# Graph attention on one core: counting without the projections, one-hots of ranking on ScalarE, masks of equal nodes on VectorE

## The chip, the cores and the metric

The kernel runs on one core of one Trainium2 chip. The time is that of one launch in device microseconds, from the first to the last instruction with what lies around them; a median of three runs is given. A profiled execution gives the trace.

## The reference

A layer of graph attention with 6250 nodes of 128 features, 8 heads and 106250 edges (a `src` and a `dst` node and 128 features each); the edges come sorted by `dst`, and the attention is grouped by `src`, in whose order they do not come.

```python
q, k, v = x @ q_w.T + q_b, x @ k_w.T + k_b, x @ v_w.T + v_b      # as (n, 8, 16)
scores = einsum('ehd,ehd->eh', q[src], k[dst]) / sqrt(16) + edge @ eb_w.T + eb_b
attn = softmax of scores over the edges of one src node
out = segment_sum(attn[..., None] * v[dst], src).reshape(n, 128) @ out_w.T + out_b
result = layernorm(x + out)
```

## The kernel before

The kernel sorts the edges by `src` and then works on tiles of 128 sorted edges. Engines run programs that are written out by hand, in order, and wait on semaphores; between the stages all engines meet. Nodes are cut into 50 buckets of 127. For each edge `hi` is its bucket and `lo` its place in the bucket plus one. Edges lie in 832 tiles of 128, and 8 tiles are one step: 104 steps.

`constants` loads the indices, works out `hi` and `lo` on VectorE, keeps three words per edge in `meta`, and clears `acc`, the sums of the last stages, on GpSimd (L181). The cast L203 is VectorE's first.

`prepare` does two things. It counts the edges of each node: VectorE makes one-hots of `lo` (L308) and of `hi` (L309) for the 8 tiles of a step, two steps of buffers deep, and TensorE adds the product of both for each tile (L411) into one table `cnt_ps`. Beside that it projects x, five buckets at a time: load, transpose, copy by ScalarE, products with the weights, biases added by VectorE (`q_out`, `kv_out`), k and v stored to `kv_rows` from ScalarE's queue, and q split on GpSimd into three bf16 parts that add up to it (`q3`). GpSimd also fills two tables in memory with blanks.

`tables` turns the counts into the first slot of each node in the sorted order.

`rank` finds each edge's slot and scatters its record. Per step, VectorE makes one-hots of `lo` (L612) and `hi` (L613), TensorE turns the first (L711) and ScalarE copies the turned ones to `hot_lo_t` (L806). `count_up` (L734 to L737) builds the table of next free slots for each of the 8 tiles in PSUM, ScalarE keeps it as `next_a` (L823) and VectorE the rest as `next_r` (L844). `same` (L749) multiplies the turned one-hots with themselves, which is 1 where two edges of a tile have one node, and VectorE keeps the part before each edge as `before` (L841). TensorE turns the edges' features (L722), ScalarE copies them (L814), TensorE makes the biases of the scores (L762, L764), ScalarE copies them (L827), and `slots` (L776 to L778, L781) brings slots and biases together. VectorE's `pick` (L864 to L870) and `place` (L876 to L887) make row numbers, and GpSimd issues one indirect DMA per tile, 8 in a step (L695), which writes 128 records of 64 bytes to `sorted_records`. A record buffer is written again four steps later, so `pick` waits for the scatters of four steps ago:

```python
dve.wait_ge(slots_ready, s + 1)
if not until(k, v, 4):
    dve.wait_ge(scattered[v], 16 * G * k)
```

`attend` gathers k and v of the sorted edges by indirect DMAs on GpSimd (L1032) and makes the attention; its ScalarE lines L1159 (Square with a bias read from SBUF) and L1168 (Relu), its VectorE line L1239 and, in `finish`, L1648 are read below for their prices. `merge` and `finish` end the layer.

## Time and profile before

| | |
|---|---|
| median of 3 runs | 2736.54 us (2733.38 to 2736.88) |
| profiled execution | 2731.93 us, its span 2730.2 us |
| busy over the span | PE 73%, DVE 65%, ACT 38%, POOL 70% |
| 33 to 227 us (counting and projections) | of 194 us: PE 166.1, DVE 138.5, ACT 8.0, POOL 56.8 |
| 240 to 1365 us (`rank`) | of 1125 us: PE 824.0, DVE 588.2, ACT 303.1, POOL 849.0; granted clock 0.82 |
| 1390 to 2590 us (`attend`) | of 1200 us: PE 957.3, DVE 925.9, ACT 686.3, POOL 885.8; granted clock 0.72 |

PE is TensorE, DVE VectorE, ACT ScalarE, POOL GpSimd, SP the engine that issues most DMAs. Lnnn is a line of the kernel. Busy time counts instructions on an engine and not its waits; a granted clock of 1.00 is TensorE's upper level.

### The profile page before, as it was taken

Reading aid. Unit: us, or ns where it says so; the run is one execution under the profiler, and the core shown is the slowest. Engines: PE = TensorE matmul, PEld = TensorE weight load, DVE = VectorE, ACT = ScalarE, POOL = GpSimd, SP = SyncE. Lnnn points to the kernel's source line nnn. Section 1 sums busy time; section 2 is a strip of 40 time slices with the busy share of each in tenths; the row PEclk is TensorE's granted clock in tenths of the full one; section 3 lists DMA queues with packets and bytes.
Section 4 is the critical chain, followed back from the end, with each engine's and each line's share of the span. In section 5 each row is a group of like instructions: output and inputs, shape, how many; then the busy total and the mean of one; then the engine's idle time right before and its main releaser. Section 6 shows DMA issues by size and latency. Waiting matters only on the chain. (4 is left out here: it accounts for less than half of the span.)

```text
span 2730.2 us, 55353 instructions
## 1 busy us (share of the span) xinstructions
PE 2004.8 (73%) x15474; PEld 1604.7 (59%) x15475; DVE 1770.7 (65%) x4796; ACT 1031.6 (38%) x2145; POOL 1897.7 (70%) x1841
## 2 busy tenths in 40 slices
PE   4887877777777777777337888887788888888315
PEld 3775755555556556555226776666676776766314
DVE  6776655554555555545227878778778788787766
ACT  0001322222222222222025556565565565665204
POOL 4222777777777777777767777777777777777345
PEclk9999888888888888888656778667777777787555
DMA  4212212211212212122024444444444444446403
GB/s 190 65 47 65 77 52 54 58 52 52 60 52 56 56 52 58 54 53 57 7 64 108 108 108 109 109 108 109 108 109 109 109 110 109 108 109 98 65 21 97
DMA packets 143801, 218.08 MB, mean 80 GB/s; under 512 B 40177, under 2 KB 100511, under 8 KB 143485
## 3 DMA queue, kind: packets, MB, share of 16 engines
q0 software_dynamic: 70528, 133.75, 20.0%
q1 hardware_dynamic: 60203, 74.08, 9.7%
q10 hardware_dynamic: 13018, 9.60, 1.4%
q8 instruction: 27, 0.44, 0.1%
q14 instruction: 25, 0.20, 0.0%
HBM read 188.81 MB, written 28.48 MB: 80 GB/s over the span
## 5 line engine op out<-in xcount | busy, mean ns | idle before, releaser
L695 POOL DMA_INDIRECT sorted_records<-rank_record,rank_row x832 | 864.4, 1039 | 282.5 <-issue 253.3
L1032 POOL DMA_INDIRECT attend_kv<-kv_rows,attend_rec x880 | 864.9, 983 | 280.6 <-issue 267.7
L1093 PE MATMUL attend_sum_ps<-attend_wv,attend_hot 128*128 128x136 f32 x1760 | 388.9, 406 | 81.8 <-ACT attend_piece L1199 45.1
L1093 PEld LDWEIGHTS attend_sum_ps<-attend_wv,attend_hot 128*128 128x128 f32 x1760 | 363.3, 303 | 96.4 <-issue 96.2
L1061 PE MATMUL attend_q_ps<-q,attend_hot_t 128*128 x2640 | 356.5, 247 | 70.2 <-DVE attend_prod L1248 59.9
L1061 PEld LDWEIGHTS attend_q_ps<-q,attend_hot_t 128*128 128x128 bf16 x2640 | 256.1, 100 | 166.3 <-issue 93.8
L864 DVE COPY rank_record<-meta 128x24 int32 (+1 forms) x104 | 19.6, 188 | 497.3 <-DMA sorted_records<-rank_record,rank_row 493.0
L1248 DVE TENSOR_TENSOR attend_prod<-attend_q_ps,attend_kv 128x512 f32<-128x512 f32 x220 | 142.2, 688 | 236.9 <-DMA attend_kv<-kv_rows,attend_rec 236.9
L1176 ACT CAST attend_hot<-attend_hot_b 128x1024 f32<-128x1024 bf16 x110 | 222.1, 2020 | 95.4 <-DVE attend_hot_b L1305 87.9
L1239 DVE TENSOR_TENSOR acc<-attend_sum_ps,acc 128x136 f32 x880 | 219.3, 295 | 5.5 <-PE attend_sum_ps L1093 2.8
L806 ACT COPY rank_hot_lo_t<-rank_turn_ps 128x1024 bf16<-128x1024 bf16 x104 | 105.2, 1012 | 284.3 <-PE rank_turn_ps L711 235.7
L764 PE MATMUL rank_bias_ps<-rank_edges_t,w_eb 128*64 128x128 f32 x1664 | 205.3, 277 | 0.0
L764 PEld LDWEIGHTS rank_bias_ps<-rank_edges_t,w_eb 128*64 128x64 f32 x1664 | 180.2, 138 | 19.1 <-issue 19.1
L1047 PE MATMUL attend_lo_ps<-identb,attend_row_b 128*128 128x128 bf16 x880 | 109.0, 262 | 110.8 <-ACT attend_row_b L1147 56.4
L734 PE MATMUL rank_next_ps<-rank_next_a,identb 128*128 128x468 bf16 x104 | 52.2, 502 | 158.9 <-DVE rank_next_r L844 158.9
L823 ACT CAST rank_next_a<-rank_next_ps 128x468 bf16<-128x468 f32 x104 | 57.0, 548 | 279.0 <-PE rank_next_ps L737 277.2
L737 PEld LDWEIGHTS rank_next_ps<-rank_hot_hi,rank_hot_lo 128*128 128x128 bf16 x832 | 109.0, 134 | 85.6 <-issue 57.1
L737 PE MATMUL rank_next_ps<-rank_hot_hi,rank_hot_lo 128*128 128x416 bf16 (+3 forms) x832 | 158.8, 360 | 0.0
L1047 PEld LDWEIGHTS attend_lo_ps<-identb,attend_row_b 128*128 128x128 bf16 x880 | 75.6, 118 | 134.3 <-issue 68.8
L1159 ACT ACTIVATE attend_off<-attend_lo_ps,attend_neg_row 128x512 bf16<-128x512 f32 x220 | 148.9, 677 | 8.9 <-PE attend_lo_ps L1047 8.9
L1183 ACT ACTIVATE attend_wv<-attend_score 128x64 f32<-128x64 f32 x110 | 28.2, 256 | 310.9 <-DVE attend_score L1261 310.9
L776 PE MATMUL rank_slot_ps<-rank_next_a,rank_hot_lo_t 128*128 128x52 bf16 x832 | 77.9, 188 | 89.8 <-DVE rank_picked L867 88.5
(263 smaller groups left out, 4173.9 us busy)
## 6 DMA issues: line engine op xcount, KB each, us to landing
rank_edges<-in_edge_attr SPq DMA_DIRECT2D x103, 512.0 KB
attend_kv<-kv_rows,attend_rec POOLq DMA_INDIRECT x880
sorted_records<-rank_record,rank_row POOLq DMA_INDIRECT x832
sorted_records<-prepare_blank POOLq DMA_DIRECT2D x8, 888.0 KB, 12.0
attend_rec<-sorted_records SPq DMA_DIRECT2D x110, 64.0 KB
merge_rows<-prepare_zero POOLq DMA_DIRECT2D x2, 1800.0 KB, 24.3
kv_rows<-prepare_kv_out ACTq DMA_DIRECT2D x9, 320.0 KB
finish_add<-merge_rows SPq DMA_DIRECT2D x1, 2880.0 KB, 15.1
```

The source lines that it names most:

```text
L695: pool.indirect_dma_start(rec_dram[:, :], bass.IndirectOffsetOnAxis(ap=row[:, v, t:t + 1], axis=0), record[:, v, t, :], None).then_inc(sca ...
L737: mm = pe.matmul(table[:, t + 1:, :], hot_lo[:, v, t, :], bcast(hot_hi[:, v, t, :], 1, G - t), start=False, stop=(t == G - 1))
L764: mm = pe.matmul(o, c["w_eb"][:, t, :], edges_t[:, u, t, :], start=False, stop=(t == G - 1))
L806: act.copy(hot_lo_t[:, v], turn_ps[:]).then_inc(lo_kept, 1)
L1032: pool.indirect_dma_start(kv[:, v, t, :], None, kv_dram[:, :], bass.IndirectOffsetOnAxis(ap=rec[:, v, t, H + 2:H + 3], axis=0)).then_inc(k ...
L1047: mm = pe.matmul(lo_ps[:, t, :], row_b[:, v, 4 * q + t:4 * q + t + 1].broadcast_to([P, P]), c["identb"][:], start=True, stop=True)
L1061: mm = pe.matmul(q_ps[:, q, t, :], hot_t[:, u, 4 * q + t, :], q3[:, ds(bucket[4 * q + t], 1), part, :], start=(part == 0), stop=(part == 2))
L1093: mm = pe.matmul(sum_ps[:, bank, i * W:(i + 1) * W], hot[:, u, t, :], wv[:, v % 4, t, :], start=True, stop=True)
L1159: act.activation(off2[:, q], lo_ps[:], ACT.Square, bias=neg_row[:, 0:1]).then_inc(squared, 1)
L1176: act.copy(hot[:, u], hot_b[:].rearrange("p n t -> p t n")).then_inc(hot_ready, 1)
L1239: dve.tensor_tensor(a, sum_ps[:, b, i * W:(i + 1) * W], a, ALU.add).then_inc(summed, 1)
L1248: dve.tensor_tensor(prod[:, q], q_ps[:, q], kv[:, v, 4 * q:4 * q + 4, 0:D], ALU.mult).then_inc(prod_ready, 1)
```

## The change

Counting loses the projections and gets rings of eight steps; for three steps in eight the one-hots of `lo` come from ScalarE as max(0, 1 - (column - lo)^2) in two instructions, Square and Relu. `acc` is cleared by ScalarE. TensorE turns `lo` once (seven transposes) and the keys go to memory by tiles (`lo_dram`). In `rank` each step loads its 1024 keys repeated on all partitions (`lo_rows`); ScalarE makes both one-hots, `hot_lo` from the column numbers and `hot_lo_t` from `lo_rows`; VectorE makes `before` from `lo_rows`, eight instructions a step; TensorE's turns and `same` go. The projections move into `rank`, one bucket in two steps: load, transpose in the even step, copy and products in the odd one, biases, the split of q on ScalarE and VectorE, the store of k and v on SP's queue. Some semaphores are shared, and the loops by fours end four steps earlier.

```diff
@@ constants
-            pool.memset(acc[:], 0.0)
...
+        @block.scalar
+        def _(act):
+            act.wait_ge(filled, 4)
+            for m in range(2):
+                act.activation(acc[:, m].rearrange("p b w -> p (b w)"), c["ones"][:, 0:1].broadcast_to([P, B * W]),
+                               ACT.Identity, scale=0.0)
...
+            act.copy(r["meta"][:, :, 0], src_c[:])
+            act.copy(r["meta"][:, :, 2], dst_c[:])
...
+            dve.tensor_copy(r["lof"][:], low[:])
@@ prepare
+    R = 8
+    ours = [v for v in range(R) if v not in (1, 4, 6)]
+    theirs = [1, 4, 6]
...
+                for t in range(G):
+                    ins = act.activation(off2[:, i, t, :], c["iota_r"][:], ACT.Square,
+                                         bias=r["lof"][:, ds((R * k + v) * G + t, 1)], scale=-1.0)
+                ins.then_inc(squared, 1)
...
+                act.activation(hot_of[:, i], off2[:, i], ACT.Relu, bias=1.0, scale=-1.0).then_inc(hot_of_ready, 1)
...
+            act.wait_ge(lo_turned, 1)
+            act.copy(lo_cols[:, 0:full, :], lo_ps[:, 0:full, :])
+            act.copy(lo_cols[0:left, full, :], lo_ps[0:left, full, :]).then_inc(lo_kept, 1)
+            in_rounds(act, step, SI // R, len(theirs))
...
+                    dve.wait_ge(hot_used, R * (k - 1) + v + 1)
+                if v in ours:
+                    dve.tensor_tensor(hot_lo[:, ours.index(v)], c["iota_g"][:], bcast(r["lo"][:, at], 1, P), ALU.is_equal)
@@ rank, SP
+            def load_lo(k, v):
+                s = 4 * k + v
+                if not until(k, v, 4):
+                    sp.wait_ge(squared_t, s - 3)
+                    sp.sem_inc(c["carrier"], 1)
+                    sp.wait_ge(before_ready, s - 3)
...
+                rows = lo_dram[ds(s * G, G), :].rearrange("(a t) e -> a (t e)", a=1)
+                sp.dma_start(lo_rows[:, v].rearrange("p t e -> p (t e)"), rows.broadcast_to([P, G * P])).then_inc(lo_in[v], 16)
@@ rank, TensorE
+            def turn_x(k, v):
+                b, i = bucket(k, v), v // 2
+                pe.wait_ge(x_in[i], 32 * (k + 1))
+                if not until(k, v, 2):
+                    pe.wait_ge(q_added, b)
+                pe.transpose(project_ps[:, 0:P], x_rows[:, i, :], c["ident"][:]).then_inc(x_turned, 1)
+
+            def project(k, v):
+                pe.wait_ge(x_kept, bucket(k, v) + 1)
+                pe.matmul(project_ps[:, P:P + 2 * D], x_t[:], c["w_kvq"][:, 0:2 * D], start=True, stop=True)
+                pe.matmul(project_ps[:, P + 2 * D:], x_t[:], c["w_kvq"][:, 2 * D:], start=True, stop=True).then_inc(projected, 1)
+
             def step(k, v):
-                if not last(k, v):
-                    turn_lo(*ahead(k, v))
                 count_up(k, v)
-                same(k, v)
                 if not last(k, v):
                     turn_edges(*ahead(k, v))
                 biases(k, v)
                 if not until(k, v, 1):
                     slots(*behind(k, v))
+                if among(bucket(k, v)):
+                    if v % 2 == 0:
+                        turn_x(k, v)
+                    else:
+                        project(k, v)
@@ rank, ScalarE
+                for t in range(G):
+                    ins = act.activation(off2[:, t, :], c["iota_r"][:], ACT.Square, bias=r["lof"][:, ds(s * G + t, 1)], scale=-1.0)
+                ins.then_inc(squared, 1)
+                act.wait_ge(lo_in[v], 16 * (k + 1))
+                act.activation(off2_t[:], lo_rows[:, v], ACT.Square, bias=c["neg_row"][:, 0:1]).then_inc(squared_t, 1)
...
+                act.activation(hot_lo[:, u], off2[:], ACT.Relu, bias=1.0, scale=-1.0).then_inc(lo_ready, 1)
...
+                act.activation(hot_lo_t[:, v], off2_t[:], ACT.Relu, bias=1.0, scale=-1.0).then_inc(lo_kept, 1)
...
+            def keep_x(k, v):
+                b = bucket(k, v)
+                act.wait_ge(x_turned, b + 1)
+                if not until(k, v, 2):
+                    act.wait_ge(projected, b)
+                act.copy(x_t[:], project_ps[:, 0:P]).then_inc(x_kept, 1)
@@ rank, VectorE
-                for q in range(2):
-                    dve.wait_ge(same_ready, 2 * s + q + 1)
-                    dve.tensor_tensor(before[:, u, 4 * q:4 * q + 4, :], same_ps[:, q], bcast(c["below"][:], 1, 4),
-                                      ALU.mult).then_inc(before_ready, 1)
+                dve.wait_ge(lo_in[v], 16 * (k + 1))
+                if not until(k, v, 2):
+                    dve.wait_ge(slots_ready, s - 1)
+                for t in range(G):
+                    ins = dve.scalar_tensor_tensor(before[:, u, t, :], lo_rows[:, v, t, :], r["lof"][:, ds(s * G + t, 1)],
+                                                   c["below"][:], ALU.is_equal, ALU.mult)
+                ins.then_inc(before_ready, 1)
```

On ScalarE, one step of `rank` was these four rows (`rank_` stands before the names of the stage's tiles; in brackets the semaphores waited for):

```order
L806 COPY rank_hot_lo_t<-rank_turn_ps 128x1024 [waits rank_slots_ready,rank_lo_turned]
L823 CAST rank_next_a<-rank_next_ps 128x468 [waits rank_slots_ready,rank_next_ready]
L814 COPY rank_edges_t<-rank_edge_ps 128x512 [waits rank_bias_ready,rank_edges_turned] x2
L827 COPY rank_bias_t<-rank_bias_ps 64x128 [waits rank_bias_ready]
L806 COPY rank_hot_lo_t<-rank_turn_ps 128x1024 [waits rank_slots_ready,rank_lo_turned]
```

An odd step is now this, ending where the next step begins:

```order
L826 CAST rank_next_a<-rank_next_ps 128x468 [waits rank_slots_ready,rank_next_ready]
L804 COPY rank_edges_t<-rank_edge_ps 128x512 [waits rank_bias_ready,rank_edges_turned] x2
L830 COPY rank_bias_t<-rank_bias_ps 64x128 [waits rank_bias_ready]
L785 ACTIVATE rank_off<-iota_r,lof 128x128 [waits rank_lo_kept]
L785 ACTIVATE rank_off<-iota_r,lof 128x128 x7
L788 ACTIVATE rank_off_t<-rank_lo_rows,neg_row 128x1024 [waits rank_lo_in3]
L792 ACTIVATE rank_hot_lo<-rank_off 128x1024 [waits rank_next_ready,rank_squared]
L796 ACTIVATE rank_hot_lo_t<-rank_off_t 128x1024 [waits rank_slots_ready,rank_squared_t]
L811 COPY rank_x_t<-rank_project_ps 128x128 [waits rank_projected,rank_x_turned]
L815 CAST q<-rank_q_out 128x128 [waits rank_q_added]
L819 CAST q<-rank_q_left 128x128 [waits rank_q_rest]
```

The copy of turned one-hots (L806) gave way to eleven instructions between `bias_t` and the next `next_a`, and the copy of x and two parts of q stand behind them in odd steps.

On TensorE, at the end of a step of `rank` (L781 is the last product of `slots`), before:

```order
L781 MATMUL rank_slot_ps<-ident,rank_bias_t 128x64 [waits rank_bias_t_kept]
L707 REGISTER_ALU
L711 MATMUL rank_turn_ps<-identb,rank_hot_lo 128x128 [waits rank_lo_kept,rank_hot_ready]
L711 MATMUL rank_turn_ps<-identb,rank_hot_lo 128x128 x7
L734 MATMUL rank_next_ps<-rank_next_a,identb 128x468 [waits rank_next_r_kept]
```

and now, at the end of an odd step (L527 is the loop's end):

```order
L746 MATMUL rank_slot_ps<-ident,rank_bias_t 128x64 [waits rank_bias_t_kept]
L757 MATMUL rank_project_ps<-w_kvq,rank_x_t 128x256 [waits rank_x_kept]
L758 MATMUL rank_project_ps<-w_kvq,rank_x_t 128x128
L527 REGISTER_ALU
L527 COMPARE_AND_BRANCH
L710 MATMUL rank_next_ps<-rank_next_a,identb 128x468 [waits rank_lo_ready,rank_hot_ready,rank_next_r_kept]
```

The products of x, which wait for ScalarE's copy of it, stand between `slots` and the next `count_up`, where the turns of one-hots stood.

On VectorE, from `place` to the next `pick` in a step of `rank`, before:

```order
L887 TENSOR_TENSOR rank_row<-rank_within,rank_group 128x8 [waits rank_joined]
L841 TENSOR_TENSOR rank_before<-rank_same_ps,below 128x512 [waits rank_same_ready] x2
L844 TENSOR_TENSOR rank_next_r<-rank_next_ps,rank_next_a 128x468 [waits rank_next_a_kept]
L612 TENSOR_TENSOR rank_hot_lo<-iota_r,lo 128x1024 [waits rank_next_ready]
L864 COPY rank_record<-meta 128x8x3 [waits rank_scattered1,rank_slots_ready]
```

and now, in an even step:

```order
L897 TENSOR_TENSOR rank_row<-rank_within,rank_group 128x8 [waits rank_bits_ready]
L857 SCALAR_TENSOR_TENSOR rank_before<-rank_lo_rows,lof,below 128x128 [waits rank_slots_ready,rank_lo_in2]
L857 SCALAR_TENSOR_TENSOR rank_before<-rank_lo_rows,lof,below 128x128 x7
L861 TENSOR_TENSOR rank_next_r<-rank_next_ps,rank_next_a 128x468 [waits rank_next_a_kept]
L904 TENSOR_TENSOR q<-rank_q_left,q 128x128 [waits rank_q_part1]
L910 TENSOR_TENSOR rank_q_left<-rank_q_out,q 128x128 [waits rank_q_part0]
L916 TENSOR_TENSOR rank_kv_out<-rank_project_ps,b_rows 128x256 [waits rank_kv_stored0,rank_projected]
L917 TENSOR_TENSOR rank_q_out<-rank_project_ps,b_rows 128x128
L874 COPY rank_record<-meta 128x8x3 [waits rank_scattered1,rank_slots_ready]
```

Eight masks that read SBUF alone stand where two read PSUM, L612 is gone, and four operations on a bucket of x stand before the next `pick`.

## Rows read from the trace of the kernel before

**Rows 1.** Timeline, ends of counting, `tables`, `rank`: start, duration, engine, [idle before].

```profile
32.88 0.69 DVE L308 TENSOR_TENSOR prepare_hot_lo<-iota_g,lo 128x1024 bf16<-128x1024 bf16 x1 [0.30 <-PEq L243]
...
229.97 0.22 PE L449 MATMUL prepare_cnt_ps<-prepare_zerob 128*128 128x52 bf16 x1
...
237.22 0.42 PE L584 MATMUL tables_tot_ps<-cnt,ones 128*128 128x52 f32 x1 [7.02 <-PEq L330]
...
246.11 1.22 DVE L612 TENSOR_TENSOR rank_hot_lo<-iota_r,lo 128x1024 bf16<-128x1024 bf16 x1 [0.54 <-PEq L524]
```

**Rows 2.** List of lines: busy us, mean ns, idle before and releasers.

```profile
L695 POOL DMA_INDIRECT sorted_records<-rank_record,rank_row x832 | 864.4, 1039 | 282.5 <-issue 253.3 <-DVE rank_row L887 29.2
```

**Rows 3.** Timeline of `rank`, scatters (POOL) and VectorE in one step.

```profile
805.17 0.63 DVE L844 TENSOR_TENSOR rank_next_r<-rank_next_ps,rank_next_a 128x468 bf16<-128x468 f32 x1
805.20 0.97 POOL L695 DMA_INDIRECT sorted_records<-rank_record,rank_row  x1 [0.30 <-issue]
805.73 1.21 DVE L612 TENSOR_TENSOR rank_hot_lo<-iota_r,lo 128x1024 bf16<-128x1024 bf16 x1
...
806.48 1.31 POOL L695 DMA_INDIRECT sorted_records<-rank_record,rank_row  x1 [0.30 <-issue]
...
811.68 0.18 DVE L864 COPY rank_record<-meta 128x24 int32 x1 [4.74 <-DMA sorted_records<-rank_record,rank_row]
```

**Rows 4.** Timeline of `constants`, GpSimd's clearing of `acc` and VectorE's first cast.

```profile
4.54 11.42 POOL L181 MEMSET acc<- 128x13600 f32 x1
...
5.75 10.65 DVE L203 CAST constants_srcf<-constants_src_c 128x832 f32<-128x832 int32 x1 [5.61 <-DMA constants_dst_c<-in_dst]
```

**Rows 5.** List of lines by form, counting.

```profile
L411 PE MATMUL prepare_cnt_ps<-prepare_hot_hi,prepare_hot_lo 128*128 128x52 bf16 x832 | 95.4, 283 | 23.1 <-DVE prepare_hot_hi L309 14.7 <-ACT prepare_x_t L464 8.3
...
L308 DVE TENSOR_TENSOR prepare_hot_lo<-iota_g,lo 128x1024 bf16<-128x1024 bf16 x104 | 81.0, 779 | 56.0 <-PE prepare_cnt_ps L411 55.7 <-PEq L243 0.3
...
L309 DVE TENSOR_TENSOR prepare_hot_hi<-iota_g,hi 128x416 bf16<-128x416 bf16 x104 | 53.7, 516 | 0.0
```

**Rows 6.** Timeline, ScalarE, in `rank`, `attend` and `finish`.

```profile
814.73 1.01 ACT L806 COPY rank_hot_lo_t<-rank_turn_ps 128x1024 bf16<-128x1024 bf16 x1 [2.11 <-PE rank_turn_ps L711]
...
820.07 1.07 ACT L814 COPY rank_edges_t<-rank_edge_ps 128x512 f32<-128x512 f32 x2 [0.51 <-PE rank_edge_ps L722]
...
1907.87 0.69 ACT L1159 ACTIVATE attend_off<-attend_lo_ps,attend_neg_row 128x512 bf16<-128x512 f32 x1
1908.45 1.14 ACT L1168 ACTIVATE attend_hot_t<-attend_off 128x512 bf16<-128x512 bf16 x2
...
2701.40 2.03 ACT L1648 ACTIVATE finish_y<-finish_res,finish_offset,finish_scale 128x128 f32<-128x128 f32 x5 [0.72 <-DVE finish_offset L1706]
```

**Rows 7.** Timeline, GpSimd, the first scatter.

```profile
267.40 1.07 POOL L695 DMA_INDIRECT sorted_records<-rank_record,rank_row  x1 [29.17 <-DVE rank_row L887]
```

**Rows 8.** Timeline, TensorE, one step of `rank`.

```profile
816.38 0.57 PE L734 MATMUL rank_next_ps<-rank_next_a,identb 128*128 128x468 bf16 x1 [1.76 <-DVE rank_next_r L844]
...
817.14 1.77 PE L737 MATMUL rank_next_ps<-rank_hot_hi,rank_hot_lo 128*128 128x416 bf16 x8
...
819.42 1.04 PE L722 MATMUL rank_edge_ps<-ident,rank_edges 128*128 128x128 f32 x8
...
820.75 1.96 PE L764 MATMUL rank_bias_ps<-rank_edges_t,w_eb 128*64 128x128 f32 x16
```

**Rows 9.** Timeline, VectorE, in `attend`.

```profile
1907.47 1.52 DVE L1239 TENSOR_TENSOR acc<-attend_sum_ps,acc 128x136 f32 x6
```

**Rows 10.** Timeline of counting, VectorE and GpSimd.

```profile
60.80 0.68 DVE L308 TENSOR_TENSOR prepare_hot_lo<-iota_g,lo 128x1024 bf16<-128x1024 bf16 x1
60.83 1.91 POOL L400 TENSOR_TENSOR q<-prepare_q_left,q 128x640 bf16<-128x640 f32 x1 [0.18 <-POOL q L397]
...
61.41 1.57 DVE L309 TENSOR_TENSOR prepare_hot_hi<-iota_g,hi 128x416 bf16<-128x416 bf16 x1
```

**Rows 11.** Windows: busy us per engine, granted clock, DMA share, GB/s.

```profile
816.30:818.00 1.70, 1.62 (x5) 0.73 (x6) 1.16 (x2) 0.00 (x0) 1.40 (x2) 0.50 0.02 5
```

More of the change, by code:

```diff
@@ L452, in _ @@
         def _(act):
-            def store(k, u):
-                act.wait_ge(kv_added, 2 * k + u + 1)
-                for p, rows, j in bucket_rows(kv_dram, 2 * k + u, end(k, u)):
-                    act.dma_start(rows, kv_out[p, u, j, :]).then_inc(kv_stored[u], 16)
-            def step(k, u):
-                s = 2 * k + u
-                act.wait_ge(x_turned, s + 1)
-                if not start(k, u):
-                    act.wait_ge(kv_ready, s)
-                act.copy(x_t[:], turn_ps[:, 0:FB, :]).then_inc(x_kept, 1)
-                if not start(k, u):
-                    store(k - 1 if u == 0 else k, 1 - u)
@@ L592, in _, with in_fours @@
             mm.then_inc(summed, 1)
-def in_fours(eng, step, steps):
-    whole = (steps - 4) // 4
+def in_fours(eng, step, steps, spare=4):
+    whole = (steps - spare) // 4
     for k in range(2):
@@ L628, in rank @@
     last = lambda k, v: fixed(k) and 4 * k + v == SI - 1
+    bucket = lambda k, v: 2 * k + v // 2
+    among = lambda b: not isinstance(b, int) or 0 <= b < B
     with ExitStack() as ctx:
@@ L827, in step @@
                 act.copy(bias_t[:, u, :], bias_ps[0:GH, 0:P]).then_inc(bias_t_kept, 1)
+                if not (last(k, v) or last(*ahead(k, v))):
+                    lo_hots(*ahead(*ahead(k, v)))
+                if v % 2 == 1:
+                    b = bucket(k, v)
+                    if among(b):
+                        keep_x(k, v)
+                    if among(b - 1):
+                        part0(b - 1, (v // 2 + 1) % 2)
+                    if among(b - 2):
+                        part1(b - 2, v // 2)
             act.wait_ge(table_ready, 1)
-            keep_lo(0, 0)
+            lo_hots(0, 0)
+            lo_hots(0, 1)
             keep_edges(0, 0)
-            in_fours(act, step, SI)
+            in_fours(act, step, SI, 8)
         @block.vector
@@ L891, in step @@
                 more = not (last(k, v) or last(*ahead(k, v)))
-                if more:
-                    next_lo(*two)
                 if until(k, v, 2):
```

383 lines of the change are left out of this document (182 added, 201 removed).

## The prediction, made before the changed kernel ran

> **What bounds the kernel now.** I read the stages first. Counting (`prepare`) runs from 32.9 to 230.2 us, `tables` from 237.2, `rank` from 246.1 [rows 1]. In `rank` the list of lines has one group that fills the stage: the 832 scatters on GpSimd, 864.4 us busy and 253.3 us of gaps between them that wait for nothing, together 1117.7 us; GpSimd waited for a row number once, 29.2 us before the first scatter [rows 2]. The timeline says the same from the other side: VectorE starts each step's `pick` only when a scatter of four steps ago has landed, and sat idle 4.74 us for it [rows 3]. So `rank` costs what 832 scatters cost, and work on other engines there is free until a step of eight scatters is filled.
>
> A scatter is 0.97 us plus a gap of 0.30 us, 1.27 us from start to start, and 832 of these are 1056.6 us. The 61.1 us above that are scatters that were held: the one at 806.48 took 1.31 us because L612 on VectorE, which reads two SBUF tensors, was running when it started; 806.94 (the end of L612) + 0.85 is its end. The scatter at 805.20 started beside L844, which reads PSUM and one SBUF tensor, and took 0.97 us [rows 3]. 61.1 us over 104 steps is 0.59 us a step.
>
> Before `rank`, two other stalls show. VectorE's cast L203 took 10.65 us beside GpSimd's clearing of `acc`, 11.42 us [rows 4]. And from the last count at 230.2 us to `tables` at 237.2 us the engines wait for the last store of k and v [rows 1].
>
> **The change, part by part.**
>
> (a) Constants. `acc` is cleared by ScalarE, so L203 should take what 832 elements take: 0.44 us of it lie after GpSimd's end (16.40 against 15.96) [rows 4], I take 0.6. Gain 10.1 us. Cover: two ScalarE passes over 6800 elements each, at 0.83 ns an element (from the rows of (b)) 11.3 us, beside VectorE's 16.5 us that remain from 16.40 to 32.88 [rows 1, 4]. VectorE's two copies to `meta` go to ScalarE, a cast `lof` and `neg_row` come: counted as nothing. -10.1.
>
> (b) Counting without the projections. VectorE makes 65 of 104 low one-hots, at most 65/104 of 81.0 + 53.7 = 104 us; TensorE's 832 products were 95.4 us [rows 5]. ScalarE makes the other 39 tiles, each eight Squares of 128 columns with a bias read from SBUF and one Relu of 1024. Price: two copies of 512 elements take 1.07 us, one of 1024 takes 1.01, so an extra instruction costs 0.06 and an element 0.83 ns; L1159, a Square of 512 with such a bias, holds the engine 0.58 us (next start), so one of 128 holds it 0.58 - 0.32 = 0.26; an input from SBUF adds 0.03 (two of L1168 in 1.14 us against L814's 1.07). I take 0.29. Bounds: 0.26, and 0.41 from L1648, five of 128 columns with two such operands in 2.03 us [rows 6]. Relu of 1024: 0.95. So 8 x 0.29 + 0.95 = 3.27 us a tile and 127.5 us for 39: ScalarE becomes the bound. With 1.9 us ahead (seven transposes and two copies for `lo_dram`) and 2.0 us behind (two tiles of products) 131.4 us, where it was 197.3. -65.9 (bounds -75 and -28).
>
> The Trainium skill prices the same instruction directly ("ScalarE: Activation LUTs", section "What ACT_TABLE_LOAD costs"): 186 ns + 0.833 ns an element, about 93 ns more for each pointer operand, and back-to-back ones overlap by 93 ns. By it a Square would hold ScalarE 0.294 us and 39 tiles 129 us, an estimate from that page; the 2.03 us of L1648 agree with it for two pointers.
>
> (c) `prepare` ends on a copy of the counts instead of the store: 7.0 us become about 0.8. -6.2.
>
> (d) First scatter. Before it came 21.3 us after `rank` began [rows 1, 7]. Now ScalarE makes the one-hots of two steps (2 us until the keys are there, then 2 x 5.3, added up below) before it copies the first edges, 1 us; TensorE follows with biases 2.3 (L764's 1.96 and the product ahead of it), `count_up` 2.5 at the half clock (816.38 to 818.91), edges and biases 3.3 (819.42 to 822.71) [rows 8], slots 0.8, and VectorE with about 3 to the row numbers: 26 us. +5.
>
> (e) Scatters. L612 leaves VectorE, the held 0.59 us a step with it. In place of L841 come eight scalar-tensor-tensor masks of 128 columns that read two SBUF tensors each, the kind that holds scatters. Price 0.24 us each, from six additions of 136 columns in 1.52 us [rows 9], 1.95 us a step, and a scatter starts inside that stretch in each step. How long does it wait, for one mask or for all eight? In counting, VectorE had L309 queued behind L308; GpSimd's L400, which started during L308, ran when L308 had ended at 61.48, and L309 was the one held, to 62.98 [rows 10]. So GpSimd gets in between two VectorE instructions, and a scatter waits for the rest of one mask, under 0.25 us. I take 0.15 us a step with what the hi one-hots (L613, now L537) and the two subtractions on queries add: 832 x 1.27 + 15.6 = 1072. -45.5.
>
> The rule that speaks against this part is in the Trainium skill, "SBUF — State Buffer", section "Who interferes with whom": a VectorE instruction with two SBUF inputs contends with a GpSimd instruction that reads SBUF, and whoever starts first keeps the port for the whole instruction. L612 and L844 agree with it; it makes the new masks blockers that L841 was not.
>
> What hides the rest. VectorE loses L612 (1.21) and L841 (1.29), gains 1.95 and, every second step, four operations on a bucket, 0.6 a step: its 4.7 us of idle time stay. TensorE loses the turns of one-hots and the products for masks, gains one transpose and two products in two steps. SP now issues per two steps two loads of keys, two of edges, two of x and two stores of k and v; each waits for something three steps back, so they come early; if the keys were a step late ScalarE would stand.
>
> ScalarE and TensorE are the thin cover. Two steps form a loop: `keep_x` on ScalarE, then `project`, then `count_up`, which stands behind it on TensorE (1.4, an estimate between 0.4, by columns at L764's 0.12 us for 128 [rows 8], and 1.5 for four times that at a loaded weight of twice the width; and 2.5), then edges and biases 3.3, `bias_t` 0.2, one-hots 8 x 0.29 + 1.04 + 0.95 + 0.95 = 5.26, then next table, edges and bias copies 1.7, one-hots 5.26, `keep_x` 0.25: 19.9 us, 9.95 a step against 10.3 of scatters. It is hidden by 0.35 us a step.
>
> **Sum.** -10.1 - 65.9 - 6.2 + 5 - 45.5 = -122.7. The profiled execution took 2731.9, so 2609; the median of the runs is 4.6 us above the profiled one: **2614 us**.
>
> **Rivals.**
>
> A, as forecast, scatters bound `rank` at 10.2 to 10.5 us a step: 2592 to 2640. Chance 0.55.
>
> B, the loop above becomes the bound, because a Square costs 0.41 (19.9 + 16 x 0.12 = 21.8, 10.9 a step), or because signals and TensorE's clock add half a microsecond at each hand-over. Then GpSimd waits for row numbers, at 10.6 to 11.4 us a step: 31 to 114 us above the forecast, 2645 to 2728. For it: the margin of 0.35. Against: 0.41 was measured with one operand more. Chance 0.23.
>
> C, a scatter waits for all eight masks. L612 cost 0.59 us a step with 1.21 us; 1.95 us would cost 0.95: 104 x 0.8 = 83 us more than I take, 2697, or 2660 if it falls on the end of the stretch. Against it: L400 [rows 10]. Chance 0.08. It is what the rule in the Trainium skill ("SBUF — State Buffer", "Who interferes with whom") would do here if VectorE kept the port from one instruction to the next.
>
> D, slower than before: TensorE stands about 5 us in two steps for `keep_x`, longer than the 1.76 us [rows 8] after which the granted clock is 0.50, its lower level of 1.2 GHz, in 816.3 to 818 [rows 11]. If it does not rise again within a step, edges and biases take 6.6 us, `count_up` 2.5, slots and projections some 2.8: about 12 us on TensorE alone, 104 x 1.7 = 177 us above the forecast's 10.3, with the loop's waits more: 2790 to 2890. It decides from 11.5 us a step, where the 77 us of (a) to (d) are used up. Against: in the same step the edges that follow, at 819.42, and the biases run at their usual 1.04 and 1.96 [rows 8]. Chance 0.05.
>
> E, better than forecast, below 2592: Squares at 0.26, no holds. Chance 0.09.
>
> **How the numbers follow.** The point is A's. A holds 2592 to 2640; adding most of B and C up to 2690 leaves E, D and B's upper end out, 0.2 in all: 2592 to 2690. A measurement of this kernel tells 0.2% (5.5 us) from no change. Faster: A, B, C and E, less a little of B: 0.93; slower: D and a worse B: 0.06; within: 0.01.
>
> **What the new profile would show.** L203 at 0.6 us; ScalarE busy through counting, 39 groups of 3.3 us, and `tables` beginning near 156 us; first scatter near 192; 832 scatters in about 1072 us, mean near 0.98 us, GpSimd waiting for row numbers little; masks at 0.2 to 0.3 us each. Wrong would be: scatters held 0.5 us and more beside L857 (C), GpSimd idle for `rank_row` in many steps (B, D), or ScalarE's Square starting 0.35 us and more apart.

## The result and the profile after

The changed kernel takes **2604.9 us** (median, 2601.9 to 2605.8) against 2734.1 us of the kernel before in the same runs: ratio 0.9523, 95% interval 0.9513 to 0.9533. Its profiled execution took 2605.2 us, with a span of 2603.4 us, 126.8 us less than before. The forecast was 2614 us, from a sum of -122.7 us.

The timeline of the changed kernel, at the places that answer to [rows 1, 4, 7]: ScalarE's clearing of `acc` (one of two passes), VectorE's first cast, the begin of `prepare`, the last count, `tables`, `rank`, its first masks, the first scatter.

```profile
2.10 5.87 ACT L195 ACTIVATE acc<-ones 128x6800 f32<-128x6800 f32 x1
...
5.93 0.59 DVE L214 CAST constants_srcf<-constants_src_c 128x832 f32<-128x832 int32 x1 [5.79 <-DMA constants_dst_c<-in_dst]
...
22.42 0.69 DVE L439 TENSOR_TENSOR prepare_hot_lo<-iota_g,lo 128x1024 bf16<-128x1024 bf16 x1 [0.30 <-PEq L253]
...
154.89 0.22 PE L399 MATMUL prepare_cnt_ps<-prepare_zerob 128*128 128x52 bf16 x1
...
155.67 0.64 PE L510 MATMUL tables_tot_ps<-cnt,ones 128*128 128x52 f32 x2 [0.56 <-PEq L337]
...
164.56 1.09 DVE L537 TENSOR_TENSOR rank_hot_hi<-iota_r,hi 128x416 bf16<-128x416 bf16 x2 [0.54 <-PEq L450]
...
170.31 2.19 DVE L857 SCALAR_TENSOR_TENSOR rank_before<-rank_lo_rows,lof,below 128x128 bf16<-128x128 bf16 x8 [3.24 <-DMA rank_lo_rows<-lo_by_tile]
...
195.67 1.07 POOL L679 DMA_INDIRECT sorted_records<-rank_record,rank_row  x1 [38.99 <-DVE rank_row L897]
```

Differences of these starts, and of those in [rows 1, 7], give each term its measured size:

| term | forecast | measured | from |
|---|---|---|---|
| (a) constants | -10.1 | -10.5 | 32.88 to 22.42 |
| (b) counting | -65.9 | -64.6 | 197.1 to 132.5 |
| (c) its end | -6.2 | -6.5 | 7.25 to 0.78 |
| (d) `rank`'s begin to the first scatter | +5 | +9.8 | 21.3 to 31.1 |
| (e) scatters | -45.5 | -49.4 | 1117.8 to 1068.4, first start to last end |
| behind the scatters | 0 | -5.7 | 1345.0 to 1339.3 |
| sum | -122.7 | -126.8 | |

The last term is not put down to the change: that stretch took 1337 to 1347 us over the kernels below, in which nothing differs there.

The list of lines of the changed kernel, the scatters (busy us, mean ns, idle before and what ended it), answers to [rows 2]:

```profile
L679 POOL DMA_INDIRECT sorted_records<-rank_record,rank_row x832 | 811.1, 975 | 296.3 <-issue 252.7 <-DVE rank_row L897 43.5
```

GpSimd waits 43.5 us for row numbers, 39.0 of it before the first scatter and 4.2 before the ninth.

**Counting.** The timeline of ScalarE over one round of eight tiles, of which it makes three:

```profile
34.22 4.78 ACT L409 ACTIVATE prepare_off<-iota_r,lof 128x128 bf16<-128x128 bf16 x16
38.90 1.05 ACT L417 ACTIVATE prepare_hot_of<-prepare_off 128x1024 bf16<-128x1024 bf16 x1
39.84 2.44 ACT L409 ACTIVATE prepare_off<-iota_r,lof 128x128 bf16<-128x128 bf16 x8
42.19 1.99 ACT L417 ACTIVATE prepare_hot_of<-prepare_off 128x1024 bf16<-128x1024 bf16 x2
44.08 0.68 ACT L409 ACTIVATE prepare_off<-iota_r,lof 128x128 bf16<-128x128 bf16 x2
```

There is no idle field: ScalarE never waits here and sets the pace. From 34.22 to 44.08 it does three tiles, 3.29 us each (forecast 3.27). A Square holds it (42.19 - 39.84) / 8 = 0.294 us; the Trainium skill ("ScalarE: Activation LUTs", section "What ACT_TABLE_LOAD costs") leads to 0.293 by its figures, an estimate (the prediction has 0.294), and the trace agrees.

**The scatters.** The timeline of VectorE and GpSimd in one step, to set beside [rows 3]:

```profile
822.82 0.17 DVE L897 TENSOR_TENSOR rank_row<-rank_within,rank_group 128x8 int32<-128x8 int32 x1
...
823.00 2.19 DVE L857 SCALAR_TENSOR_TENSOR rank_before<-rank_lo_rows,lof,below 128x128 bf16<-128x128 bf16 x8
...
824.15 1.08 POOL L679 DMA_INDIRECT sorted_records<-rank_record,rank_row  x1 [0.30 <-issue]
...
825.17 0.65 DVE L861 TENSOR_TENSOR rank_next_r<-rank_next_ps,rank_next_a 128x468 bf16<-128x468 f32 x1
...
825.54 0.96 POOL L679 DMA_INDIRECT sorted_records<-rank_record,rank_row  x1 [0.31 <-issue]
```

Eight masks take 2.19 us, 0.27 each (forecast 0.24). The scatter that starts at 824.15, in the fifth mask, is held 0.12 us, not the 1.04 us that remain of all eight. The scatter at 825.54 starts beside L861, which reads PSUM, and is not held.

**ScalarE and TensorE.** The timeline of TensorE over two steps, where the forecast saw the thin cover; [rows 8] answer to it.

```profile
811.25 1.22 PE L757 MATMUL rank_project_ps<-w_kvq,rank_x_t 128*128 128x256 f32 x2 [6.18 <-ACT rank_x_t L811]
...
815.06 1.78 PE L696 MATMUL rank_edge_ps<-ident,rank_edges 128*128 128x128 f32 x8
...
821.31 1.07 PE L696 MATMUL rank_edge_ps<-ident,rank_edges 128*128 128x128 f32 x8
```

The same transposes of edges take 1.78 us behind the wait of 6.18 us and 1.07 us in the next step. Windows of these two steps and the next two (busy us of PE, its weight loads, DVE, ACT, POOL; then the granted clock, which answers to [rows 11]):

```profile
809.80:816.50 6.70, 5.25 (x21) 3.99 (x22) 1.18 (x5) 2.65 (x7) 4.89 (x6) 0.50 0.03 6
816.60:830.10 13.50, 8.94 (x107) 7.23 (x105) 10.24 (x40) 11.73 (x28) 10.45 (x11) 1.00 0.48 138
830.30:836.95 6.65, 5.21 (x21) 3.94 (x22) 1.39 (x5) 2.60 (x7) 4.95 (x6) 0.50 0.03 6
837.10:850.60 13.50, 8.93 (x107) 7.22 (x105) 10.51 (x41) 11.74 (x28) 10.45 (x11) 1.00 0.47 138
```

The clock is at its lower level (0.50, 1.2 GHz) when TensorE comes out of the wait at 811.25, and 5.3 us after that, at 816.5, it rises to the upper one. It falls again during the next wait and rises at 837.0, 20.48 us after the rise before; so it goes on from 420 to 1180 us, one rise in every two steps.

The waits of VectorE in 420 to 1180 us (us in total, times, longest) no longer have a landed scatter among them, as they had in [rows 3]:

```profile
DVE rank_next_r L861 <- ACT rank_next_a L826: 200.3, 38, 5.7
DVE rank_record L874 <- PE rank_slot_ps L746: 99.5, 37, 2.7
```

So nothing in this stretch of `rank` waits for the scatters, and the scatters wait for nothing either: row numbers at 822.99 (end of L897) are taken by the scatter at 824.15, 1.16 us later; it is 1.1 to 1.2 us in every second step and 5.7 to 5.9 in the others, from the tenth to the ninetieth. Two steps take 20.48 us, in the scatters, in the loop of ScalarE and TensorE, and from one rise of the clock to the next. Which of them sets that figure can't be read from this trace alone; the experiments from loop_plus on ask it.

### The profile page after: what moved, and what is told of

Same layout as the page of the kernel before. It is cut to its first block and busy times, and to the rows that moved or that the text cites. A ratio compares the mean times of both kernels' runs of the same rounds, so it can differ in the third digit from the quotient of the medians.

```text
span 2603.4 us, 57924 instructions
## 1 busy us (share of the span) xinstructions
PE 1831.6 (70%) x13817; PEld 1487.2 (57%) x13818; DVE 1723.8 (66%) x5458; ACT 1626.0 (62%) x3682; POOL 1780.7 (68%) x1799
## 5 line engine op out<-in xcount | busy, mean ns | idle before, releaser
L679 POOL DMA_INDIRECT sorted_records<-rank_record,rank_row x832 | 811.1, 975 | 296.3 <-issue 252.7
L1124 PE MATMUL attend_sum_ps<-attend_wv,attend_hot 128*128 128x136 f32 x1760 | 370.5, 392 | 73.3 <-ACT attend_piece L1230 60.5
L1092 PE MATMUL attend_q_ps<-q,attend_hot_t 128*128 x2640 | 342.7, 271 | 85.2 <-DVE attend_prod L1279 79.7
L1124 PEld LDWEIGHTS attend_sum_ps<-attend_wv,attend_hot 128*128 128x128 f32 x1760 | 343.5, 288 | 88.8 <-issue 88.6
L757 PE MATMUL rank_project_ps<-w_kvq,rank_x_t 128*128 128x256 f32 x100 | 61.1, 714 | 310.3 <-ACT rank_x_t L811 310.3
L785 ACT ACTIVATE rank_off<-iota_r,lof 128x128 bf16<-128x128 bf16 x832 | 254.8, 395 | 13.9 <-DVE rank_record L935 13.8
L861 DVE TENSOR_TENSOR rank_next_r<-rank_next_ps,rank_next_a 128x468 bf16<-128x468 f32 x104 | 67.0, 645 | 291.2 <-ACT rank_next_a L826 291.2
L857 DVE SCALAR_TENSOR_TENSOR rank_before<-rank_lo_rows,lof,below 128x128 bf16<-128x128 bf16 x832 | 228.0, 347 | 7.9 <-DMA rank_lo_rows<-lo_by_tile 3.2
L757 PEld LDWEIGHTS rank_project_ps<-w_kvq,rank_x_t 128*128 128x128 f32 x100 | 25.1, 311 | 317.2 <-ACT rank_x_t L811 317.2
L696 PE MATMUL rank_edge_ps<-ident,rank_edges 128*128 128x128 f32 x832 | 147.6, 337 | 12.8 <-DMA rank_edges<-in_edge_attr 9.2
```

The source lines that it names most:

```text
L679: pool.indirect_dma_start(rec_dram[:, :], bass.IndirectOffsetOnAxis(ap=row[:, v, t:t + 1], axis=0), record[:, v, t, :], None).then_inc(sca ...
L696: mm = pe.transpose(edge_ps[:, q, t, :], edges[:, u, 4 * q + t, :], c["ident"][:])
L785: ins = act.activation(off2[:, t, :], c["iota_r"][:], ACT.Square, bias=r["lof"][:, ds(s * G + t, 1)], scale=-1.0)
L857: ins = dve.scalar_tensor_tensor(before[:, u, t, :], lo_rows[:, v, t, :], r["lof"][:, ds(s * G + t, 1)], c["below"][:], ALU.is_equal, ALU. ...
L1092: mm = pe.matmul(q_ps[:, q, t, :], hot_t[:, u, 4 * q + t, :], q3[:, ds(bucket[4 * q + t], 1), part, :], start=(part == 0), stop=(part == 2))
L1124: mm = pe.matmul(sum_ps[:, bank, i * W:(i + 1) * W], hot[:, u, t, :], wv[:, v % 4, t, :], start=True, stop=True)
```

## The experiments

All are edits of the changed kernel (0.9523). "Scatters" is first start to last end in the profile, "rest" what follows them to the end of the span.

| run | median us | ratio, interval | first scatter | scatters | rest |
|---|---|---|---|---|---|
| changed kernel | 2604.9 | 0.9523, 0.9513 to 0.9533 | 195.7 | 1068.4 | 1339.3 |
| clear_back | 2615.1 | 0.9571, 0.9555 to 0.9587 | 205.5 | 1068.3 | 1339.7 |
| two_theirs | 2565.9 | 0.9395, 0.9379 to 0.9410 | 154.1 | 1068.3 | 1339.7 |
| loop_plus | 2605.3 | 0.9538, 0.9523 to 0.9554 | 195.9 | 1068.9 | 1339.6 |
| keep_early | 2596.4 | 0.9508, 0.9492 to 0.9523 | 195.2 | 1060.5 | 1337.4 |
| loop_plus3 | 2651.4 | 0.9692, 0.9674 to 0.9710 | 194.3 | 1111.4 | 1342.6 |
| warm | 2601.6 | 0.9530, 0.9517 to 0.9543 | 195.6 | 1065.6 | 1337.6 |
| big_masks | 2638.4 | 0.9636, 0.9610 to 0.9662 | 195.3 | 1096.8 | 1345.1 |
| dead_stt | 2628.8 | 0.9607, 0.9590 to 0.9624 | 195.7 | 1076.3 | 1345.4 |
| dead_tt | 2616.3 | 0.9558, 0.9542 to 0.9574 | 195.8 | 1070.5 | 1347.0 |
| best | 2555.5 | 0.9361, 0.9348 to 0.9373 | 150.9 | 1060.0 | 1343.0 |

**clear_back: part (a) undone.**

```diff
-            for m in range(2):
-                act.activation(acc[:, m]..., c["ones"]..., ACT.Identity, scale=0.0)
+            pool.memset(acc[:], 0.0)
```

> The changed kernel with one part undone: GpSimd clears acc again, as one fill behind its constants, and ScalarE does not. If VectorE's first conversion waits out that fill, it stands near 10.6 us again (0.59 us in the changed kernel), prepare starts near 32.8 us instead of 22.42, and the time is that of the changed kernel, 2604.9 us, plus 10 us: 2615. The rival, that the 10 us came from something else in constants (fewer waits, other placing), leaves the conversion at 0.6 us and the time at 2605.

The timeline of VectorE's cast in `constants` and the first line of `prepare`:

```profile
6.06 10.36 DVE L212 CAST constants_srcf<-constants_src_c 128x832 f32<-128x832 int32 x1 [5.92 <-DMA constants_dst_c<-in_dst]
...
32.31 0.69 DVE L437 TENSOR_TENSOR prepare_hot_lo<-iota_g,lo 128x1024 bf16<-128x1024 bf16 x1 [0.30 <-PEq L251]
```

The cast waits out the fill again, everything behind it is 9.8 us later at the first scatter, and the rest is unchanged. (a) is shown.

**two_theirs: who bounds counting.**

```diff
-    ours = [v for v in range(R) if v not in (1, 4, 6)]
-    theirs = [1, 4, 6]
+    ours = [v for v in range(R) if v not in (3, 7)]
+    theirs = [3, 7]
```

> The changed kernel with ScalarE making the one-hots of two of a round's eight tiles in prepare (tiles 3 and 7) in place of three, VectorE the other six. My theory: counting goes at ScalarE's pace, 3.29 us for each of its tiles, so a round of eight tiles falls from 9.86 to about 6.6 us (VectorE then has 6 x 0.61 + 8 x 0.29 = 6.0 us of work in it, TensorE 64 products at about 0.1 us = 6.4), 13 rounds x 3.3 = 42 us less: 2563. Rival: VectorE or TensorE hold the round at about 8 us or more, because each waits for the other's single buffer of a tile; then 24 us less or nothing: 2581 to 2605.

The timeline of ScalarE, one round:

```profile
64.10 4.78 ACT L409 ACTIVATE prepare_off<-iota_r,lof 128x128 bf16<-128x128 bf16 x16
68.78 1.99 ACT L417 ACTIVATE prepare_hot_of<-prepare_off 128x1024 bf16<-128x1024 bf16 x2
...
70.68 0.68 ACT L409 ACTIVATE prepare_off<-iota_r,lof 128x128 bf16<-128x128 bf16 x2
```

A round takes 6.58 us, two tiles of 3.29, still ScalarE's pace; the first scatter comes 41.6 us earlier and the time falls by 39. The bound that the forecast gave to counting is shown, and so is that the share of three tiles was one too many.

**loop_plus: half a microsecond more in the loop.**

```diff
+                    act.copy(spare[:], bcast(c["ident"][:], 1, 4))
                     if among(b):
                         keep_x(k, v)
```

> The changed kernel with one idle copy of 128x512 f32 on ScalarE ahead of the copy of x in every second step of rank (the result is not used; some 0.5 us each, 50 times). Forecast's theory: the loop of ScalarE and TensorE is 0.35 us a step shorter than the eight scatters, 0.7 in two steps, so 0.5 us is hidden and the time stays at 2605 (to 2607). Rival, from the row numbers that are ready the same 1.2 us ahead of the scatter that takes them in step after step: the loop has no margin and rank follows it at once: 50 x 0.5 = 25 us more, 2630, and GpSimd then waits for row numbers in every second step.

The timeline of the copy, the projection behind it and the transposes of edges, then windows:

```profile
812.10 0.61 ACT L836 COPY rank_spare<-ident 128x512 f32<-128x512 f32 x1
...
812.92 1.22 PE L758 MATMUL rank_project_ps<-w_kvq,rank_x_t 128*128 128x256 f32 x2 [6.70 <-ACT rank_x_t L812]
...
816.74 1.26 PE L697 MATMUL rank_edge_ps<-ident,rank_edges 128*128 128x128 f32 x8
```

```profile
812.90:817.00 4.10, 4.08 (x16) 2.81 (x17) 0.00 (x0) 0.42 (x3) 3.19 (x4) 0.50 0.04 8
817.20:830.50 13.30, 9.50 (x112) 7.78 (x111) 10.25 (x38) 11.59 (x28) 9.95 (x12) 1.00 0.45 139
830.90:837.50 6.60, 4.09 (x16) 2.82 (x17) 1.41 (x6) 2.86 (x6) 5.07 (x6) 0.50 0.03 6
837.70:851.20 13.50, 9.48 (x112) 7.77 (x110) 10.65 (x40) 11.86 (x29) 10.15 (x12) 1.00 0.45 137
```

The time did not move, as the forecast's cover of 0.7 us in two steps wants. But the cover is not idle time: row numbers were still taken 1.1 to 1.2 us after they were ready, where a shorter loop would have run ahead. What gave the half microsecond back is TensorE: the stretch at 0.50 is 4.2 us long and not 5.3, and the transposes took 1.26 us and not 1.78. The clock rises at 817.1 and again at 837.6, still 20.48 us apart: in each period TensorE started later against the rise, did less at half speed, and the loop kept the length that it had.

**keep_early: the loop made shorter.**

```diff
+                if v % 2 == 1 and among(bucket(k, v)):
+                    keep_x(k, v)
                 if not (last(k, v) or last(*ahead(k, v))):
                     lo_hots(*ahead(*ahead(k, v)))
...
-                    if among(b):
-                        keep_x(k, v)
```

> The changed kernel with the copy of x in rank's odd steps moved ahead of the squares and hinges, so that TensorE's projection and next table follow some 5 us earlier. If the scatters alone bound rank, row numbers run ahead until VectorE waits for landed scatters again, as in the kernel before, and the time falls only by the 4.2 us gap behind the first eight scatters: 2600 to 2605. If the loop bounds it, rank falls to what the scatters need by themselves, 16 x 1.262 us and holds of 0.16 us in two steps, 20.35 in place of 20.48: 7 us and the gap of 4: 2594.

The waits of VectorE in 420 to 1180 us:

```profile
DVE rank_record L874 <- DMA sorted_records<-rank_record,rank_row: 306.3, 75, 6.8
```

Now VectorE waits for landed scatters in nearly every step, as in [rows 3]: the scatters bound `rank`, with 20.40 us in two steps, and the gap before the ninth scatter is gone. The scatters take 7.9 us less, the medians are 8.5 lower (by the ratios some 4 us, with intervals that touch). The 7.9 us are that gap and 3.8 us of the scatters' own time (811.1 us busy in the changed kernel, 807.3 here): GpSimd did not wait for row numbers behind the ninth scatter in either kernel, so the 0.08 us in two steps are time for which scatters were held. By itself this does not show which side set the 20.48 us, as other holds alone could do it; big_masks below does.

**loop_plus3: more in the loop.** The same edit with `spare` and the copy three times as wide.

> As the run with the idle copy of 128x512 on ScalarE in every second step of rank, but with 128x1536 f32, some 1.6 us each. A fixed margin of 0.7 us in two steps (0.35 a step) would be used up: 0.9 us more in two steps, 50 x 0.9 = 45 us, 2650. The rival comes from the granted clock: TensorE begins the projection at clock 0.50 after a wait, and the clock came back 5.27 us after that beginning in the changed kernel and 4.2 us after it with the 0.5 us copy, so that half-speed work shrank by 0.53 us, as much as was added, and two steps stayed at 20.47 to 20.48 us. By it 1.6 us more shrink the half-speed stretch to some 2 us, two steps stay near 20.5 us, and the time at 2605 to 2615.

The timeline, answering to that of loop_plus, and the list of lines for the scatters:

```profile
814.89 1.47 ACT L836 COPY rank_spare<-ident 128x1536 f32<-128x1536 f32 x1
...
816.57 1.22 PE L758 MATMUL rank_project_ps<-w_kvq,rank_x_t 128*128 128x256 f32 x2 [7.57 <-ACT rank_x_t L812]
...
820.38 1.34 PE L697 MATMUL rank_edge_ps<-ident,rank_edges 128*128 128x128 f32 x8
...
883.49 1.95 PE L697 MATMUL rank_edge_ps<-ident,rank_edges 128*128 128x128 f32 x8
```

```profile
L680 POOL DMA_INDIRECT sorted_records<-rank_record,rank_row x832 | 821.6, 988 | 327.8 <-issue 256.5 <-DVE rank_row L899 71.3
```

Two steps took 21.31 us on the mean. The copy holds ScalarE 1.36 us (814.89 to the next start at 816.25), so 0.83 of 1.36 us came through and 0.53 were given back, as many as with the short copy. GpSimd now waits for row numbers (71.3 us, before 43.5). The time is the one of the fixed margin, 2650; the expectation from the clock, 2605 to 2615, missed. The half-speed stretch did not settle at one shorter length, but goes round four cases: the projections at 816.57, 837.98, 858.96, 879.68 and 901.90 are 21.41, 20.98, 20.72 and 22.22 us apart, with stretches at 0.50 of 4.4, 3.5, 3.0 and 6.1 us behind them (the transposes take 1.34, 1.07, 1.07 and 1.95 us). A stretch longer by 3.2 us makes a period longer by 1.5. The clock's rises are 20.48 us apart three times and then 23.89 once, 21.33 on the mean, which is again the period of the loop. Why an added 1.36 us leads to this round, and half a microsecond to none, is open.

**warm: no half-speed stretch behind the wait.**

```diff
                     else:
+                        for t in range(20):
+                            pe.matmul(warm_ps[:], c["identb"][:], bcast(c["iota_r"][:], 1, 4), start=False, stop=False)
                         project(k, v)
```

> The changed kernel, with 20 products of TensorE that nobody reads (128x512 bf16, some 4 us) where it waits 6.2 us for the copy of x in every second step of rank. In the changed kernel TensorE comes out of that wait at clock 0.50 and the clock comes back 5.28 us later. If that half-speed stretch is what makes the loop's two steps 20.48 us, the projection, the next table and the transposes now run at clock 1.00, the loop is 2 us or more shorter than the scatters, row numbers run ahead until VectorE waits for landed scatters, and the time is that of the run with the copy of x moved ahead: 2596. If the loop's length comes from elsewhere, or the scatters alone set it, rank stays at 20.48 us in two steps and the time at 2605.

The timeline of TensorE, and VectorE's waits in 420 to 1180 us:

```profile
816.98 4.49 PE L773 MATMUL rank_warm_ps<-iota_r,identb 128*128 128x512 bf16 x20
821.91 0.70 PE L758 MATMUL rank_project_ps<-w_kvq,rank_x_t 128*128 128x256 f32 x2 [0.44 <-ACT rank_x_t L816]
...
823.87 1.07 PE L697 MATMUL rank_edge_ps<-ident,rank_edges 128*128 128x128 f32 x8
```

```profile
DVE rank_record L879 <- DMA sorted_records<-rank_record,rank_row: 302.1, 74, 6.6
```

Projection and transposes run at full speed, from the first to the second in 1.96 us where it was 3.81, and the scatters become the bound, 20.43 us in two steps. Before VectorE begins to wait for them, the projections come 17.9 us apart (217.50, 235.39, 253.29 and on to 396.67, at clock 1.00): that is the loop at full speed, 2.6 us below 20.48. So it was the half-speed products that made the loop as long as the scatters. In time it is worth 2.8 us of scatters, within what the ratio can tell from nothing: the gap before the ninth scatter stays (3.9 us), and the expected 2596 was 5.6 us too low.

**big_masks, dead_stt, dead_tt: what holds a scatter.** The first makes the masks in two operations; the others add one idle operation at the end of every second step.

```diff
-                for t in range(G):
-                    ins = dve.scalar_tensor_tensor(before[:, u, t, :], lo_rows[:, v, t, :], r["lof"]..., c["below"][:], ...)
+                dve.tensor_tensor(before[:, u], lo_rows[:, v], bcast(r["lo"]..., 2, P), ALU.is_equal).then_inc(equal_ready, 1)
+                dve.wait_ge(equal_ready, s + 1)
+                dve.tensor_tensor(before[:, u], before[:, u], bcast(c["below"][:], 1, G), ALU.mult).then_inc(before_ready, 1)
```

> The changed kernel with rank's masks made by two operations of VectorE over 128x1024 bf16 (equal to the tile's keys, times below; some 0.6 us each) in place of eight of 128x128 with a register-free per-node operand (2.19 us). VectorE has 1 us less to do a step. If what a scatter waits for is the rest of the one VectorE operation that it meets, the two hold it as the 128x1024 one-hots did before, 0.48 us each in 8 steps of 10: 2 x 104 x 0.8 x 0.48 = 80 us more, 2685, with 80 us more in the scatters' own time. If VectorE's share of time decides, the scatters are held less than now and the time is 2600 to 2605.

> The changed kernel with one idle operation of VectorE at the end of every second step of rank, where it waits 2.7 us for the slots: equal-and-multiply over 128x1024 bf16 in the masks' form (scalar and tensor, some 1.1 us; result not used). If a scatter waits for the rest of any operation that reads two tensors from SBUF, this one holds one scatter by up to 1.1 us, about 0.7 on the mean, 52 times: 36 us more, 2640. If the form of the masks is the reason that they hold scatters little (84 of 832, by 0.11 us), whatever the length, the scatters stay at 0.96 to 0.98 us and the time at 2605.

> As the run with the idle equal-and-multiply, with a plain product of two bf16 tensors of 128x1024 in its place (some 0.6 us, the form of the one-hots that held scatters before by 0.48 us). Both theories expect holds of about 0.5 us where a scatter is met, in 8 cases of 10: 52 x 0.8 x 0.48 = 20 us more, 2625. If neither holds here, 2605.

The timelines of the three kernels, VectorE's operation and the scatters around it:

```profile
822.48 1.22 DVE L856 TENSOR_TENSOR rank_before<-rank_lo_rows,lo 128x1024 bf16<-128x1024 bf16 x1
823.33 1.20 POOL L679 DMA_INDIRECT sorted_records<-rank_record,rank_row  x1 [0.31 <-issue]
823.73 0.69 DVE L859 TENSOR_TENSOR rank_before<-rank_before,below 128x1024 bf16<-128x1024 bf16 x1
```

```profile
838.65 1.27 DVE L932 SCALAR_TENSOR_TENSOR rank_spare<-iota_g,neg_row,below 128x1024 bf16<-128x1024 bf16 x1
839.52 1.24 POOL L680 DMA_INDIRECT sorted_records<-rank_record,rank_row  x1 [0.30 <-issue]
```

```profile
817.98 0.68 DVE L932 TENSOR_TENSOR rank_spare<-iota_g,below 128x1024 bf16<-128x1024 bf16 x1
818.98 0.96 POOL L680 DMA_INDIRECT sorted_records<-rank_record,rank_row  x1 [0.30 <-issue]
```

In big_masks the scatter at 823.33 has 0.37 us of L856 before it and is 0.24 us longer than the unheld 0.96; in dead_stt the one at 839.52 has 0.40 before it and is 0.28 longer. Over all held scatters in the three traces the hold is the rest of the operation that reads two tensors in SBUF, less 0.12 us, for both forms; beside operations that read PSUM there is none. So the length of the masks, not their form, is why they hold little. The Trainium skill says ("SBUF — State Buffer", section "Who interferes with whom") that a VectorE instruction with two SBUF inputs contends with a GpSimd instruction that reads SBUF, and that the port pair they share is an exclusive lock; the trace agrees for a scatter that starts second, to the 0.12 us. For an operation of VectorE that starts second it does not: L612 took 1.22 us in the 70 cases of the kernel before in which it began during a scatter, as it did otherwise. The sizes missed, all to the high side: 28 us more in the scatters where 80 were expected (one of the two operations is met, not both; L856 takes 1.22 us, and 102 scatters met it with 0.46 us left on the mean), 8 where 36, and 2 where 20. Scatters and VectorE keep one rhythm, so that an operation is met in every period or hardly ever: the plain product held a scatter twice in 52 times, since one mostly started just ahead of it and the next behind its end (818.98, behind 818.66). The medians of dead_stt and dead_tt rose by 23.9 and 11.4 us, more than the scatters of their profiled executions did. In these the rest, where nothing was edited, is 6.1 and 7.7 us longer; the profiled execution of dead_stt, 2619.1 us, is also 9.7 below its median, and no trace shows where those lie, so its 8 us of holds stand for that execution alone.

big_masks also tells whose figure the 20.48 us is. The timeline of two projections:

```profile
380.67 1.22 PE L757 MATMUL rank_project_ps<-w_kvq,rank_x_t 128*128 128x256 f32 x2 [6.20 <-ACT rank_x_t L811]
...
401.14 1.22 PE L757 MATMUL rank_project_ps<-w_kvq,rank_x_t 128*128 128x256 f32 x2 [6.18 <-ACT rank_x_t L811]
```

From the third step to the thirty-second, two steps of scatters took 21.4 to 22.4 us there, and the projections came 20.46 to 20.49 us apart from the fifth period on, while row numbers ran further ahead of the scatters, from 6 to 24 us. So the loop has that period by itself and does not take it from the scatters. In the changed kernel it is 0.08 us longer than what the scatters need (keep_early), and the scatters, which wait nowhere, are held by as much more.

**best: three edits together.** two_theirs, keep_early, and `rank`'s first loads and Squares without the wait for VectorE's fills:

```diff
-            sp.wait_ge(table_ready, 1)
             in_fours(sp, step, SI, 8)
@@ load_x
+                if until(k, v, 1):
+                    sp.wait_ge(table_ready, 1)
@@ scalar
-            act.wait_ge(table_ready, 1)
             lo_hots(0, 0)
```

> The changed kernel with three edits: ScalarE makes two of a round's eight tiles in prepare, the copy of x stands ahead of the squares in rank's odd steps, and rank's first loads of keys and edges and ScalarE's first squares no longer wait for the two fills of VectorE. If the terms add: 39 us from counting (2565.9 against 2604.9), 8 from the loop (2596.4 against 2604.9), some 2 from the first loads, 2555. If the waits overlap (the first scatter is set by something else, or rank's gap behind the first eight scatters comes back), 2560 to 2566.

The timeline of the first scatter:

```profile
150.86 1.07 POOL L680 DMA_INDIRECT sorted_records<-rank_record,rank_row  x1 [35.81 <-DVE rank_row L897]
```

The terms add: 3.2 us earlier at the first scatter than in two_theirs, 1060.0 us of scatters, 2555.5 us. That is 1.7% below the changed kernel (1.5 to 1.9 by the ends of the two intervals).

## Why the prediction came out as it did

**The frame held.** The end is set by the scatters' first start and their own time, and the terms (a), (b) and (c) are within 1.3 us of what they measured; clear_back and two_theirs show the first two by themselves. The price of the Square, from ScalarE's rows in `attend` and `finish` [rows 6], was right to 0.01 us.

**(e) was right in its decisive choice.** That a scatter waits for the rest of one mask, which [rows 10] suggested, is what the runs show; rival C is out. The sum over 1068.4: 832 starts 1.262 us apart are 1050, holds 811.1 - 832 x 0.957 = 15 (forecast 15.6), the gap before the ninth scatter 4. The term was 3.9 us too small because unheld scatters now start 0.008 us closer, 6.6 us over all, while the gap took 4 back; the masks were dearer than priced (0.27 for 0.24) at no cost. Why unheld scatters are shorter (0.958 us for 0.967) is open.

**(d) was mis-sized, +9.8 for +5.** The keys were on the chip 5.75 us after `rank` began (164.56 to 170.31) where 2 were taken, since SP's first load stood behind VectorE's fills; best takes that wait out and comes 3.2 us earlier. The edges and biases of the first steps also ran at half speed (granted clock 0.52 from 179.4 to 185.3), 1.94 and 3.52 us for 1.04 and 1.96 [rows 8]. Together that is 6.2 us; the other steps of the chain took about 1 us less than the sum gave them.

**The step that failed is "It is hidden by 0.35 us a step".** The loop of 19.9 us took edges and biases behind the projection at 3.3 us, the full-speed rows of before [rows 8]; projection and next table, taken at half speed, were right (3.9, measured 3.81). Behind the longer wait they took 3.96 (815.06 to 819.02), because the clock was still at 0.50, and two steps took 20.48, where the scatters needed 20.40: not 0.7 us less but 0.08 more. Against rival D the prediction used the same rows, that the edges run at their usual speed in the same step; that did not carry over to a wait of 6.2 us. Nor is the loop a sum of fixed terms: its period and the distance of the clock's rises are the same 20.48 us, half a microsecond more cost nothing (loop_plus), and the clock kept up makes it 2.6 us shorter (warm). D itself is out, since the clock came back within the step. Rival B was half right: the loop set the pace in `rank` (big_masks, keep_early, warm), at a price of 0.08 us in two steps and not 0.6 us and more. B expected GpSimd to wait for row numbers; it did not behind the ninth scatter, and the price lies in the holds. That the forecast's time stood is luck: the loop stopped just short of costing something.

**The point** is 9 us above the result: 4.1 from the sum and the rest from the 4.6 us that were added for the median of before over its profiled execution, which the changed kernel does not have (2604.9 against 2605.2). In the sum errors of both signs cancel: (d) and (b) came out 4.8 and 1.3 us dearer, (e) and the stretch behind the scatters 3.9 and 5.7 cheaper.

## What to carry to other kernels

Where a wait of one engine is made longer, price what comes behind it at the clock that rows show behind waits of that length, not at the speed of the same rows elsewhere. An operation of VectorE that reads two tensors in SBUF costs a scatter what is left of it at that moment, so eight short ones of 2.19 us in all were cheaper than two long ones of 1.91. If neither side of a pipeline is seen waiting, look at how far one runs ahead of the other: a lead that stays the same means that the follower alone sets no pace, and a run in which the follower is slower shows whether the leader keeps its period.
